# Output-weight products of the second block on moved ahead of a block's fourth down tile, and the low part of the tokens subtracted on VectorE in place of GpSimd

## The diff under test

TensorE computes the output-weight products of block i + 2 at the end of step i, behind the router of block i + 1 and ahead of the fourth down tile of block i; before, those products opened step i + 1. Block 1's products stay where they were. VectorE subtracts the high part of the tokens (`leave_xf_low`) behind the turn of the heads; before, GpSimd did. VectorE's fourth add of the shared result and the finding of places (`find_place`) move from the end of a step into the next one, behind its residual add and behind its first norm; in the last steps they stay at the end. `find_place` has a semaphore and count of its own (`link_place`), and a filling loop at its end is gone. GpSimd scatters the rows of a block one step later, behind both inverse deviations and ahead of the sums.

```diff
-    VEC_STEPS = 17
+    VEC_STEPS = 11
+    PLACE_STEPS = 6
...
+    def link_place(self, dve, i, instruction):
+
+        self.placing += 1
+        instruction.then_inc(self.place_step, 1)
+        dve.wait_ge(self.place_step, self.PLACE_STEPS * i + self.placing)
...
@@ -1562,8 +1569,6 @@
                         part(pe, i + 1, nxt, 1 - odd)
 
                 opening = isinstance(i, int) and i == 0
-                if not opening:
-                    front(f.times_wo)
                 for n in range(IC):
                     gate(i, n, odd)
                     up(i, n, odd)
@@ -1584,6 +1589,8 @@
                 if nxt is not None:
                     pe.wait_ge(added, BT * i + 2)
                 front(f.route)
+                if after is not None:
+                    f.times_wo(pe, i + 2, after, odd)
                 down(i, 3)
                 if nxt is None:
                     expert_up(0)
@@ -1845,10 +1852,15 @@
                     if nxt is not None:
                         part(dve, i + 1, nxt, 1 - odd)
 
+                behind = nxt is not None and not (isinstance(i, int) and i == 0)
                 front(f.add_heads)
+                if behind:
+                    add_shared(i - 1, 3, 1 - odd, batch)
                 if nxt is not None:
                     times_up(i, 0)
                 front(f.norm_first)
+                if behind:
+                    f.find_place(dve, i, batch, odd)
                 if nxt is not None:
                     times_up(i, 1)
                 front(f.scale_second)
@@ -1861,15 +1873,19 @@
                 add_shared(i, 1, odd, batch)
                 if after is not None:
                     f.turn_heads(dve, i + 2, after, odd)
+                if nxt is not None:
+                    f.leave_xf_low(dve, dve_stood, nc.vector.tensor_tensor, i + 1, nxt, 1 - odd)
                 add_shared(i, 2, odd, batch)
                 front(f.choose)
                 front(f.make_score)
-                add_shared(i, 3, odd, batch)
+                if after is None:
+                    add_shared(i, 3, odd, batch)
                 if nxt is None:
                     turn_rows(1)
                     times_up(BLOCKS, 0)
                     copy_up(1)
-                front(f.find_place)
+                if after is None:
+                    front(f.find_place)
 
             def step(batch):
                 last = isinstance(batch, int) and batch == BATCH - 1
@@ -1946,11 +1962,10 @@
                 f.make_rstd(pool, i, 0)
                 f.make_rstd(pool, i, 1)
                 if not isinstance(i, int) or i >= 2:
+                    scatter_rows(i - 1, 1 - odd)
                     scatter_sums(i - 2, odd)
                 if isinstance(i, int) and i == BLOCKS - 1:
                     scatter_sums(i - 1, 1 - odd, range(BT - 1))
-                f.leave_xf_low(pool, pool_stood, nc.gpsimd.tensor_tensor, i, None, odd)
-                scatter_rows(i, odd)
 
             def step(batch):
                 front(2 * batch + 1, 1)
@@ -1981,6 +1996,7 @@
             pool.wait_ge(sum_tails_set, 16 * EXPERTS)
             scatter_rows(0, 0)
             by_batch(pool, step)
+            scatter_rows(BLOCKS - 1, 1)
             scatter_sums(BLOCKS - 2, 0, range(BT - 1, BT))
             scatter_sums(BLOCKS - 1, 1)
             for j in range(SLOTS):
```

More of the change, by code:

```diff
@@ L709, in __init__ @@
         self.front_step, self.up_done, self.added = b.sem("front_step"), b.sem("up_done"), b.sem("added")
+        self.place_step, self.placing = b.sem("place_step"), 0
         self.row_tails_set, self.sum_tails_set = b.sem("row_tails_set"), b.sem("sum_tails_set")
@@ L919, in find_place @@
         nc = self.nc
+        self.placing = 0
         dve.wait_ge(self.ranked, i + 1)
@@ L922, in find_place @@
         ranks = self.route_ps[:, self.RANKS:self.RANKS + (BT + 1) * EXPERTS].rearrange("p (t e) -> p t e", e=EXPERTS)
-        self.link(dve, i, nc.vector.tensor_tensor(self.rank[:], ranks[:, :BT],
+        self.link_place(dve, i, nc.vector.tensor_tensor(self.rank[:], ranks[:, :BT],
                                         self.counts[:].unsqueeze(1).to_broadcast(wide), ALU.add))
[L925 to L928, removed]
+        self.link_place(dve, i, nc.vector.tensor_tensor(self.counts[:], self.counts[:], ranks[:, BT], ALU.add))
+        self.link_place(dve, i, nc.vector.tensor_tensor(self.rank[:], self.rank[:], self.chosen[:], ALU.mult))
+        self.link_place(dve, i, nc.vector.tensor_reduce(self.rank_now[:], self.rank[:], X, ALU.add))
+        self.link_place(dve, i, nc.vector.scalar_tensor_tensor(self.place[:], self.first[:], float(REGION), self.rank_now[:],
                                                ALU.mult, ALU.add))
@@ L933, in find_place @@
         wait(dve, self.token_used, i - 1)
-        self.link(dve, i, nc.vector.tensor_scalar(self.token[:, odd], self.token[:, odd], float(2 * BLOCK), None, ALU.add))
-        while self.n < self.VEC_STEPS:
-            self.link(dve, i, nc.vector.tensor_copy(self.place[:, :1], self.place[:, 1:2]))
+        self.link_place(dve, i, nc.vector.tensor_scalar(self.token[:, odd], self.token[:, odd], float(2 * BLOCK), None, ALU.add))
     def make_rstd(self, pool, i, which):
```

## What the kernel has to compute

```python
x = _layernorm(x + attention(x, Wq, Wk, Wv, Wo))      # 16 heads, rotary, causal; Wo at its end
normed = _layernorm(x, ln_w, ln_b)
logits = xf @ router_w                                # xf: normed, 4096 x 256
top_idx = jnp.argmax(logits, axis=-1)
top_score = jax.nn.sigmoid(jnp.max(logits, axis=-1))
routed = sum over e of (silu(xe @ gate_w[e]) * (xe @ up_w[e])) @ down_w[e]   # xe = xf * top_score where top_idx == e
shared = silu(xf @ sh_gate) * (xf @ sh_up) @ sh_down
x = _layernorm(x + (x + routed + shared))
```

## Baseline

| | |
|---|---|
| time, median of 3 runs | 973.74 us (971.75 to 973.87) |
| the profiled execution's own time | 972.68 us |
| span of its profile | 970.8 us |
| TensorE busy, share of the span | 930.2 us, 96% |
| VectorE | 753.0 us, 78% |
| ScalarE | 471.5 us, 49% |
| GpSimd | 381.3 us, 39% |
| block steps, by the timeline | from about 560 to 767 us |

### One profiled run, no edit

One profiled execution on the slowest core, in us unless ns is written; L12 is line 12 of the kernel. 1 busy time (PEld: TensorE's weight loads), 2 busy tenths in 40 slices (PEclk: granted clock), 3 DMA queues, 4 the chain that ended last, 5 costly groups with the idle time before them and its releaser, 6 DMA issues. The chain is left out here.

```text
span 970.8 us, 19415 instructions
## 1 busy us (share of the span) xinstructions
PE 930.2 (96%) x6196; PEld 553.5 (57%) x6196; DVE 753.0 (78%) x1837; ACT 471.5 (49%) x655; POOL 381.3 (39%) x497
## 2 busy tenths in 40 slices
PE   9999899999999999999998899989988999999996
PEld 5555443334334333343333277777776899947996
DVE  5889899999999899999995767776766466566564
ACT  2543466766676666667766722222222223364321
POOL 8995332222222322322233225544445233433434
PEclk9999999999999999999999999999998999999998
DMA  8797454436665464755711197333316232223321
GB/s 310 194 253 197 67 72 59 60 51 89 96 98 76 68 100 57 105 77 72 160 16 13 14 297 230 80 78 83 88 52 212 73 90 79 71 60 84 85 68 45
DMA packets 174816, 98.99 MB, mean 102 GB/s; under 512 B 132480, under 2 KB 161408, under 8 KB 171520
## 3 DMA queue, kind: packets, MB, share of 16 engines
q1 hardware_dynamic: 161344, 71.85, 39.1%
q0 software_dynamic: 4800, 13.38, 3.9%
q10 hardware_dynamic: 8576, 12.58, 3.8%
HBM read 65.05 MB, written 32.31 MB: 100 GB/s over the span
## 5 line engine op out<-in xcount | busy, mean ns | idle before, releaser
L1136 ACT ACTIVATE probs<-scores_ps 128x1024 f32<-128x1024 f32 (+3 forms) x384 | 289.7, 807 | 111.4 <-PE scores_ps L1077 108.6
L308 DVE TENSOR_REDUCE maxima<-max_ps 128x1 f32<-128x512 f32 (+2 forms) x352 | 227.3, 682 | 24.7 <-PE max_ps L266 18.6
L266 PE MATMUL max_ps<-k_stack,q_stack 96*128 96x512 bf16 (+3 forms) x768 | 221.4, 329 | 4.0 <-DVE maxima L303 1.1
L1217 POOL TENSOR_SCALAR_AFFINE_SELECT probs<-probs 128x512 f32<-128x512 f32 x128 | 81.7, 638 | 295.5 <-ACT probs L1136 294.6
L1077 PE MATMUL scores_ps<-q_stack,k_stack 99*128 99x512 bf16 (+3 forms) x768 | 182.7, 327 | 2.9 <-ACT probs L1136 1.3
L1097 PE MATMUL out_ps<-probs,v_ones 128*32 128x512 f32 (+3 forms) x1536 | 163.6, 498 | 3.5 <-POOL probs L1217 3.0
L266 PEld LDWEIGHTS max_ps<-k_stack,q_stack 96*128 96x128 bf16 x768 | 73.9, 96 | 156.6 <-DVE maxima L308 60.6
L303 DVE CUSTOM_DVE_ANT_0 masked_out<-max_ps,mask_wide 128x384 bf16<-128x384 f32 (+1 forms) x256 | 149.7, 621 | 10.0 <-PE max_ps L266 5.5
L1611 ACT ACTIVATE silu<-gate_ps 128x512 f32<-128x512 f32 x68 | 40.6, 598 | 200.6 <-PE gate_ps L1512 111.8
L1077 PEld LDWEIGHTS scores_ps<-q_stack,k_stack 99*128 99x128 bf16 x768 | 67.0, 98 | 65.1 <-ACT probs L1136 15.6
L1975 POOL DMA_INDIRECT out<-out_t,target_i x36 | 45.2, 1257 | 89.0 <-DVE out_t L1904 89.0
(11 more groups left out here) (221 smaller groups left out, 1370.8 us busy)
## 6 DMA issues: line engine op xcount, KB each, us to landing
k_stack<-k_parts SPq DMA_DIRECT2D x96, 128.0 KB, 4.3
q_stack<-q_parts SPq DMA_DIRECT2D x96, 128.0 KB, 7.2
q_parts<-parts SPq DMA_DIRECT2D x32, 192.0 KB, 3.2
k_parts<-parts SPq DMA_DIRECT2D x32, 192.0 KB, 3.2
sums_in<-expert_sums SPq DMA_DIRECT2D x31, 136.0 KB, 2.1
heads_rows<-heads_out SPq DMA_DIRECT2D x128, 32.0 KB, 1.9
res<-in_x SPq DMA_DIRECT2D x8, 512.0 KB, 4.2
heads_in<-heads_rows SPq DMA_DIRECT2D x64, 64.0 KB, 3.3
```

What stands on the lines that cost most here:

```text
L266: last = nc.tensor.matmul(part, self.q_stack[:ROWS, u.slot, h0 + k, t * P:(t + 1) * P], self.k_stack[:ROWS, u.slot, h0 + k, chunk * BLOCK: ...
L308: nc.vector.tensor_reduce(self.maxima[:, u.slot, chunk, h0:h0 + heads, t], self.bank("piece", u.i, n)[:, :heads * keys].rearrange("p (h k) ...
L1136: nc.scalar.activation(probs[:, s % RING, 2 * pair:2 * pair + 2, n0:], scores_ps[:, pair, :, n0:], ACT.Exp).then_inc(exp_done, 1)
L1217: nc.gpsimd.affine_select(out=tile, in_=tile, compare_op=ALU.is_ge, fill=0.0, base=0, pattern=[[0, GROUP], [1, P]], channel_multiplier=-1) ...
```

## Forecast, written ahead of the run

TensorE was taken to bound the block stage. Terms of 11.5 (five steps), 1.8 (block 0), 1.0 and 1.7 (block 6) were summed to 16 us; 973.7 - 16.5 gave 957 us, range 952 to 963.

## Measured

New time over old: 0.9764, so faster.

| | before | after |
|---|---|---|
| time, median | 972.75 us (969.91 to 973.87, 4 runs) | 949.57 us (948.44 to 949.93, 4 runs) |
| span of the profiled execution | 970.8 us | 947.5 us |
| TensorE busy | 930.2 us | 921.5 us |
| first gate of block 0 | 556.5 us | 557.7 us |
| first gate of block 1 | 589.4 us | 588.3 us |

The ratio is 0.9764, with a 95% interval of 0.9739 to 0.9789: faster by 2.4%, 23 us. From the first expert gate to the end the two traces differ by less than 0.1 us, so all of it came out of the block stage. First gates here and in the windows are taken at the end of the matmuls before them; the timelines show them up to 0.4 us earlier.

The account below looks back on a forecast made before the run.

Parts of the forecast that it names:

- The first wait goes: Rank counting's 1.85 us wait for VectorE's choice goes, as 3.69 us of products stand between route and fourth down tile.
- Most of the second wait goes, with 0.9 us of slack: Down products' wait, about 1.1 us, mostly goes: norm chain starts some 2 us earlier, about 0.9 us slack before transposes.
- VectorE and GpSimd shut each other out: VectorE's 1.99 us comparison waits out GpSimd's 2.34 us subtraction; moving that costs VectorE 1.2 us, returns about 1.8 us.
- The sum: 2.4 us of idle time per step, 11.5 us in five steps: TensorE's idle time in block steps, 2.4 us each, nearly all removed in five steps: 11.5 us.
- 1.7 for the products at a low clock: Block 6's output-weight products, 5.39 us after an idle wait, run again at 3.7 us: 1.7 us gained.
- The last step, with no products to move, keeps its wait: At the last block step's end the wait stays; no gain was counted.
- Block 6's down wait: The wait of block 6's down products was to give 1.0 us.
- room either way: Allowance around 957 us for the clock around the last two blocks; no size of its own.
- Block 0's end, 1.8 us: The end of block 0 was to give 1.8 us.
- The way to the other side: GpSimd's back-to-back scatters double VectorE's 4.8 us before transposes, adding about 1 us to six steps: 980 us; slower 0.05.

Follow-up runs that it names:

- The swap alone: Kernel before with one change: VectorE subtracts the low part, behind the turn of the heads, in place of GpSimd; 968.91 us, ratio 0.9957.

## Afterwards

### Why the prediction went the right way and fell short

The direction was right, and so was the main mechanism; the size, 16.5 us, was off, as 23.2 us were measured, below the range of 952 to 963 us. The terms of the sum add up to 16.0 us, not to the 16.5 that were taken off; that slip is small beside the miss.

**The main cause.** In the kernel before, TensorE lost 3.2 us to waits in each 26.6 us step of the block stage. Rank counting started 3.84 us behind the fourth down tile where it starts 1.72 us behind it after the change, as it waited for VectorE's choice of the expert: 2.1 us. The second down tile started 2.75 us behind the first in place of 1.72, as the first waited for hidden chunks (gate times up, which the down products read): 1.0 us. After the change a step lasts 23.4 us and TensorE is busy throughout. The order on TensorE is needed for it: with the products alone put back at the start of a step the kernel took 969.61 us, 20 us more than with the whole change. It does nothing by itself: moved alone, with VectorE's and GpSimd's lists as before, the products made the kernel slower, 979.54 us. With GpSimd's scatter of rows also moved behind the inverse deviations it took 968.07 us, with VectorE's finding of places and fourth add moved too 956.09 us, and with the subtraction on VectorE, the whole change, 949.57 us. The parts only pay together, because the products that cover the choice also put the ranks later, and whatever needs the ranks had to leave VectorE's and GpSimd's way into the next norm.

**The first wait goes.** Right: with the products and the fourth down tile behind route, the choice is ready 1.7 us before rank counting needs it, and the 1.85 us of idle time that the trace of before shows there are gone.

**Most of the second wait goes, with 0.9 us of slack.** Right: VectorE's residual add starts 1.6 us ahead of the gates instead of 0.5 us behind, and the tokens are normed 1.0 us before TensorE turns them.

**VectorE and GpSimd shut each other out.** Right for these two operations: VectorE's comparison of 32 columns took 1.99 us while GpSimd subtracted and 0.19 us once it didn't, and the subtraction takes 1.23 us on VectorE, as its residual add does, against 2.34 us on GpSimd. With the subtraction back on GpSimd in the changed kernel, VectorE's stretched operation is again one with two operands in SBUF: it took 3.00 us and ended within 0.1 us of GpSimd's. The Trainium skill says in "SBUF — State Buffer", section "Who interferes with whom", that a VectorE instruction with two SBUF inputs contends with a GpSimd instruction that reads SBUF, over an exclusive lock, and that issue order decides who blocks. The trace agrees on the contention; the order it doesn't show, as the stretched operation is recorded 0.6 us ahead of the subtraction that it waited out. The swap alone took 968.91 us, a ratio of 0.9957 (0.9942 to 0.9973) to the kernel before, since VectorE's subtraction then stands ahead of what TensorE waits for.

**The sum: 2.4 us of idle time per step, 11.5 us in five steps.** This step failed first. The 2.4 us were the step's length less TensorE's busy time; but busy time counts modelled ends of matmuls that stood waiting, and the 126 matmuls which a step of before was called busy with for 24.14 us take 23.37 us when nothing interrupts them, so that 3.2 us could be had. The prediction had a better figure in hand, its own two waits of 1.85 and about 1.1 us, and did not use it. From the first gate of block 1 to that of block 6 the time fell from 135.0 to 117.1 us: 17.9, where the prediction had 11.5 and 1.7 for the products at a low clock, 13.2 together.

**The last step, with no products to move, keeps its wait.** This failed too, and it was priced at nothing. The wait at the end of block 6 fell from 2.64 to 1.61 us, 1.0 us, as the choice was no longer held up by GpSimd: in the kernel before one of VectorE's 4-column operations there took 2.78 us and ended as GpSimd's subtraction did. Block 6's down wait gave 0.6 us, where 1.0 was forecast for it, so the two together make the 1.6 us by which block 6's step became shorter. Block 7 up to the first expert gate fell from 19.2 to 16.5 us, 2.7 us that the prediction had left to "room either way". All of that is clock: behind the 2.64 us of idle time the next 5 us ran at a granted clock of 0.50, the lower of TensorE's two levels; after 1.61 us of idle time and a down tile it stayed at 1.00. With the subtraction back on GpSimd the wait was 3.12 us, and the first matmuls of block 7 took 1.20 us in place of 0.71. The Trainium skill has this in "TensorE: Matmul & The Clock Gate", Part 1: the throttled clock is the default, and activity releases it; the trace agrees, with 0.50 behind the idle time and 1.00 again later in block 7. That the shorter wait kept the clock up is likely and not shown: in all three kernels that wait 1.6 us at this place block 7 starts at 1.00, but with the products moved alone the kernel waited 2.64 us there too, and its block 7 also started at 1.00.

**Block 0's end, 1.8 us.** About right: from its first gate to block 1's the time fell by 2.2 us. The attention stage ended 1.1 us later in the profiled execution after than in the one before, so that 2.2 + 17.9 + 1.6 + 2.7 - 1.1 gives the 23.3 us by which the spans differ.

**The way to the other side.** GpSimd's eight scatters, now back to back behind the second norm's inverse deviation, were feared to hold VectorE up. They did not: the norm's two passes take 1.67 us each, as before.

### What to carry to other kernels

When an engine's list is reordered to cover a wait, follow what the moved piece delays: here the ranks came later, and the work that needs them had to be moved on two other engines before the new order paid. Take idle time from a stretch of the same instructions without waits, not from length less busy time. And give the matmuls behind a wait a price for the clock, as a range: in the profiled execution of the kernel before, those behind two short waits took some 4.4 us longer at the lower clock, while others behind waits as long ran at full clock.

### What the runs showed of the hardware

By the times below, VectorE can hold up GpSimd's scatters too. In the kernel after, the fourth scatter of sums overlaps VectorE's subtraction, which reads two operands in SBUF. Where the subtraction was there first, in five steps, the scatter takes 1.78 to 1.93 us instead of 0.96 and ends some 0.8 us after it; in the one step where the scatter began 0.06 us earlier it takes 0.96 us and nothing waits. GpSimd's timeline and VectorE's, two steps:

```profile
629.84 1.23 DVE L821 TENSOR_TENSOR xf_split<-xf_t,xf_split 128x1024 fp32r<-128x1024 f32 x1 [1.78 <-ACT xf_split L815]
630.09 1.81 POOL L1957 DMA_INDIRECT expert_sums<-total,place_i  x1 [0.30 <-issue]
```

```profile
653.37 0.96 POOL L1957 DMA_INDIRECT expert_sums<-total,place_i  x1 [0.30 <-issue]
653.43 1.22 DVE L821 TENSOR_TENSOR xf_split<-xf_t,xf_split 128x1024 fp32r<-128x1024 f32 x1 [2.00 <-ACT xf_split L815]
```

Whether a wait drops the clock isn't read from its length alone. In the kernel before, TensorE waited 1.85 us for the choice in most steps at a granted clock of 1.00, and the same 1.85 us ahead of block 6's products were followed by 0.68 over 5.4 us. With the products moved alone, waits of 2.89 and 3.02 us ahead of the up products left it at 1.00, where 2.72 us in another step were followed by 0.50; and the 2.64 us at the end of block 6 left it at 1.00, where the same 2.64 us in the kernel before were followed by 0.50. So the clock's share of a gain can differ between executions: of 28 of the kernel before, those with a mean granted clock of 0.990 or 0.991 took 971.6 to 975.3 us and those with 0.995 took 969.6 to 970.0, still 20 us above the kernel after. The runs here leave open what else decides it.
